# Layer 0 attention: how the rows of maxima reach the stack, products of constants near its end, and where a table of ones is loaded

## The chip, the cores and the metric

The kernel runs on one core of a Trainium2 chip. The metric is the device time of one execution in microseconds (us), taken as the median of several runs; 1 % of it is the smallest difference that the text below calls a difference.

## The reference, cut to what matters

Two transformer layers run over x of shape (4, 512, 256): modulated layer norm, attention, modulated layer norm, mixture of experts, each with a gated residual. The change lies wholly in the attention of layer 0:

```python
q, k = rope(proj(wq, bq)), rope(proj(wk, bk))          # 16 heads of 16
scores = jnp.einsum('bhqd,bhkd->bhqk', q, k) / jnp.sqrt(jnp.float32(hd))
attn = jax.nn.softmax(scores, axis=-1)
ctx = jnp.einsum('bhqk,bhkd->bhqd', attn, v)
return ctx @ wo.T + bo
```

Four batches of 512 rows with 16 heads are 64 score matrices of 512 by 512. The softmax subtracts each query's maximum.

## The kernel before, in words

`attention0` treats the 64 (batch, head) pairs in 16 groups of four heads (G0 to G15, four groups to a batch). A group is eight steps, and the loop at the end of the function writes out, for each step s, what TensorE, VectorE, ScalarE, GpSimd and SyncE do in it. Each engine then works through its own list in that order and waits on semaphores; nothing reorders it at run time.

One group runs through these stages:

- Scores (`tensor_scores`, L779): query rows by keys, for two heads at once, into two PSUM banks. The contraction has 48 rows, high and low halves of the split numbers, in partitions 0 to 47 (one head) and 64 to 111 (the other) of the tile `a_stk`. VectorE takes minus the maximum of each query (`vector_max`, L791).
- Turning the maxima round: after step 7 GpSimd splits the maxima into high and low parts (`gpsimd_ncol`, L803, L805), TensorE transposes them (`tensor_nT`, L816), ScalarE copies the result from PSUM to the tile `a_nrow` (`scalar_nrow`, L825), and GpSimd sends it by DMA to rows 48 and 49 (and 112 and 113) of `a_stk` (`gpsimd_nmax`, L835): four transfers of two rows for each group, one for each pair of heads and each half of the partitions.
- Scores again, turned (`tensor_turned`, L855): keys by query rows. The contraction now has 50 rows: rows 48 and 49 hold ones on the side of the keys and minus the maximum on the side of the queries, so that the product comes out with the maximum already taken off. The first of a group waits for the transfers (`nmax_in`). ScalarE takes the exponential (`scalar_exp`, L870) out of banks 4 and 5 in turn, so that TensorE and ScalarE hand the two banks back and forth.
- Products with the values (`tensor_pv`, L884, every second step), the division by the sums, the output projection (`tensor_out`, `tensor_last_out`, lines 127 to 129), the transposes back and the residual (`tensor_back`, `tensor_last_back`, L467).

In the loop the scores of a group stand 13 steps ahead of its turned scores; the maxima are split at step 8, transposed at step 9 and sent at step 10, and the turned scores begin at step 13. GpSimd has other work in the same list: it brings the split queries and keys of the next half batch from DRAM into `a_stk` (`gpsimd_stack`, L754, 4 transfers for each of two operands), splits rope results (L699) and the layer norm's output (L1099), and normalises (L912, L942). All transfers that GpSimd issues go through the software queue q0. SyncE issues the transfers to the DRAM tensor `stacks` (`sync_to`, L710) and four transfers of about 1.3 MB that fill the slots of the experts (`fill_slots`, L196), all on the hardware queue q1.

After the last group's scores (step 127) TensorE has only turned scores, products with values and the last projection left: the drain, steps 128 to 150. The end of the function is followed by a barrier (`barrier`, L131) in which SyncE waits for every semaphore that was ever raised and then releases all engines into the next stage.

The ones for rows 48 and 49 come by two transfers of GpSimd (L592) at the very start, ahead of its first memset.

## Time and profile before

| what | us |
|---|---|
| median of 3 runs (1404.15, 1413.9, 1414.5) | 1413.9 |
| the profiled execution | 1405.13 |
| its span, first to last instruction | 1403.8 |

The span and the execution's own time differ by 1.3 us. Layer 0's attention runs from the start to the barrier at about 331 us of the span. In the rows, the number in square brackets is the time the engine sat idle before the instruction and what released it; "PEclk" is the granted TensorE clock, where 1.00 is 2.4 GHz and 0.50 is 1.2 GHz; a DMA share of 1.00 means all 16 DMA engines busy.

### The profile page before, as it was taken

What the parts mean: (1) busy time and instruction counts of PE and PEld (TensorE: products, weight loads), DVE (VectorE), ACT (ScalarE), POOL (GpSimd) and SP (SyncE); (2) the same over time, 40 slices, a digit from 0 to 9 for tenths busy, and PEclk for the clock granted to TensorE, in tenths of its full rate; (3) what the DMA queues carried; (4) which work ended last, traced back from release to release, by engine and by line L of the source; (5) the groups of instructions that cost most, each with busy time, mean ns of one, the idle gap of its engine ahead of it and who ended that gap; (6) DMA issues with size and microseconds to landing.
All of it is one profiled execution on the core that took longest, in us unless ns stands there. A gap on an engine that the chain in (4) does not pass through costs nothing.

```text
span 1403.8 us, 22417 instructions
## 1 busy us (share of the span) xinstructions
PE 1268.4 (90%) x6405; PEld 894.8 (64%) x6405; DVE 864.1 (62%) x2629; ACT 780.9 (56%) x1911; POOL 446.8 (32%) x580
## 2 busy tenths in 40 slices
PE   5689898887889998899999999999999997999994
PEld 5434343334556776678877777777877765687773
DVE  5578877744563365675577567757666765433555
ACT  3278766653432445676666666666666653266552
POOL 5333634220435644200010015001510141455553
PEclk9699999987999999999999999999999998999997
DMA  7542617315113553044100001000100018655774
GB/s 219 134 96 47 122 35 144 88 36 209 66 39 113 160 165 110 31 156 150 58 1 1 15 7 56 1 16 1 46 16 16 2 46 333 215 158 156 211 201 137
DMA packets 79061, 133.70 MB, mean 95 GB/s; under 512 B 13772, under 2 KB 52692, under 8 KB 77276
## 3 DMA queue, kind: packets, MB, share of 16 engines
q1 hardware_dynamic: 61984, 92.13, 21.3%
q0 software_dynamic: 15712, 38.25, 10.1%
q10 hardware_dynamic: 1248, 1.90, 0.4%
q8 instruction: 56, 0.92, 0.3%
q14 instruction: 61, 0.50, 0.1%
HBM read 76.93 MB, written 60.00 MB: 98 GB/s over the span
## 4 chain that ended last, share of the span: by engine, by line
PE 64%; DVE 13%; issue 8%; POOL 5%; ACT 5%; DMA 5%; SPq 0%; DVEq 0%; POOLq 0%; ACTq 0%
PE psum L127 8%; PE psum L2009 8%; PE psum L129 8%; PE psum L128 8%; PE psum L2670 5%; PE psum L2543 4%; PE psum L1980 4%; PE psum L2716 3%; POOL results L2739 3%; PE psum L855 3%; PE psum L884 3%; PE psum L2577 2%; DVE psum L1944 2%; PE psum L779 1%; DVE a_nmax L791 1%
## 5 line engine op out<-in xcount | busy, mean ns | idle before, releaser
L791 DVE TENSOR_REDUCE a_nmax<-psum 128x2 f32<-128x1024 f32 x128 | 155.2, 1219 | 56.3 <-PE psum L779 55.2
L1955 ACT ACTIVATE a_spare<-psum,a_nmax 128x128 f32<-128x128 f32 (+3 forms) x256 | 135.0, 527 | 91.2 <-DVE a_nmax L1944 81.5
L870 ACT ACTIVATE a_et<-psum 128x512 f32<-128x512 f32 x256 | 139.2, 595 | 79.7 <-PE psum L855 76.0
L2739 POOL DMA_INDIRECT results<-r_fin,r_to x134 | 134.6, 1005 | 121.4 <-ACT r_fin L2731 58.4
L2009 PE MATMUL psum<-a_et,a_v 128*128 128x512 f32 (+3 forms) x512 | 170.1, 434 | 1.6 <-DVE a_ctx L2026 1.3
L1944 DVE CUSTOM_DVE_ANT_0 psum<-psum,a_spare 128x128 f32<-128x128 f32 (+3 forms) x256 | 127.1, 497 | 63.0 <-PE psum L129 56.5
L2670 PE MATMUL psum<-m_w,m_xT 128*128 x536 | 150.4, 403 | 0.0
L1989 ACT ACTIVATE a_et<-psum 128x128 f32<-128x128 f32 (+3 forms) x256 | 111.5, 436 | 44.3 <-PE psum L1980 41.5
L855 PE MATMUL psum<-a_stk 50*128 50x512 f32 x256 | 107.5, 490 | 21.0 <-ACT a_et L870 12.7
L127 PE MATMUL psum<-a_kT,a_q 128*128 128x128 f32 (+3 forms) x256 | 118.4, 463 | 1.3 <-ACT a_spare L1955 1.3
L1980 PE MATMUL psum<-ident,a_spare 128*128 128x128 f32 x640 | 113.0, 274 | 1.7 <-DVE a_spare L1968 1.7
L1854 POOL TENSOR_TENSOR a_kT<-a_spare,a_kT 128x512 fp32r<-128x512 f32 x12 | 15.3, 1273 | 299.3 <-ACT a_kT L1849 299.3
L2716 PE MATMUL psum<-m_w,m_hidT 128*128 (+1 forms) x346 | 103.0, 398 | 7.8 <-DVE m_hidT L2706 6.8
L1966 DVE RECIPROCAL a_rinv<-a_rsum 128x1 f32<-128x1 f32 x256 | 41.6, 162 | 110.2 <-ACT a_spare L1955 103.0
L855 PEld LDWEIGHTS psum<-a_stk 50*128 50x128 f32 x256 | 43.5, 197 | 102.3 <-ACT a_et L870 75.8
L1968 DVE TENSOR_SCALAR a_spare<-a_spare,a_rinv 128x128 f32<-128x128 f32 (+3 forms) x256 | 102.3, 400 | 9.0
L2687 DVE TENSOR_TENSOR m_hid<-m_silu,psum 128x128 f32<-128x128 f32 (+1 forms) x134 | 40.5, 302 | 103.6 <-ACT m_silu L2680 99.5
L2009 PEld LDWEIGHTS psum<-a_et,a_v 128*128 128x128 f32 x512 | 90.7, 189 | 16.7 <-DVE a_ctx L2026 2.7
L2670 PEld LDWEIGHTS psum<-m_w,m_xT 128*128 128x128 f32 x536 | 91.4, 190 | 13.3
L779 PE MATMUL psum<-a_stk 48*128 48x512 f32 x256 | 93.1, 479 | 2.9 <-DVE a_nmax L791 2.4
L2731 ACT ACTIVATE r_fin<-psum,r_to 128x256 f32<-128x256 f32 x134 | 63.4, 473 | 44.1 <-PE psum L2716 34.5
L1980 PEld LDWEIGHTS psum<-ident,a_spare 128*128 128x128 f32 x640 | 76.0, 140 | 12.7 <-ACT a_et L1989 2.5
(331 smaller groups left out, 2952.8 us busy)
## 6 DMA issues: line engine op xcount, KB each, us to landing
r_xs<-slots SPq DMA_DIRECT2D x134, 129.0 KB, 2.4
slots<-empty SPq DMA_DIRECT2D x12, 1290.0 KB, 6.5
m_w<-in_experts SPq DMA_DIRECT2D x16, 768.0 KB, 14.5
stacks<-a_qk SPq DMA_DIRECT2D x32, 256.0 KB, 3.7
a_stk<-stacks POOLq DMA_DIRECT2D x32, 256.0 KB, 5.5
r_shared_hid<-results SPq DMA_DIRECT2D x12, 512.0 KB
m_w<-in_experts SPq DMA_DIRECT2D x4, 1216.0 KB, 13.7
a_stk<-stacks POOLq DMA_DIRECT2D x32, 128.0 KB, 6.2
```

Of the source, the lines that this page charges most:

```text
L127: self.pe.matmul(out, lh, rh, start=start, stop=False, skip_group_check=True)
L128: self.pe.matmul(out, lh, rl, start=False, stop=False, skip_group_check=True)
L791: dve.tensor_reduce(nmax[:, G % 2, qt, 2 * p:2 * p + 2], psum[:, n:n + 2, :], AX.X, ALU.max, negate=True).then_inc(s_max.sem, 1)
L855: pe.matmul(psum[:, 4 + hh, :], pair[rows, 1, kt * P:(kt + 1) * P], pair[rows, 0, :], start=True, stop=True).then_inc(s_sT.sem, 1)
L870: act.activation(et[:, n % NET, 2 * p + hh, :], psum[:, 4 + hh, :], ACT.Exp).then_inc(s_e.sem, 1)
L1944: dve.tensor_tensor_reduce(psum[:, n, 0:W], psum[:, n, 0:W], mask[:, S - W:S], 1.0, BIG, ALU.add, ALU.min, nmax[:, u % NE, :]).then_inc(s_ ...
L1955: act.activation(e[:, u % NE, 0:W], psum[:, n, 0:W], ACT.Exp, bias=nmax[:, u % NE, :], scale=-1.0, accum_out=rsum[:, u % NE, :]).then_inc( ...
L1980: mm = pe.transpose(psum[:, n, c:c + P], e[:, u % NE, kt * P:(kt + 1) * P], k.ident[:, :])
L2009: mm = pe.matmul(psum[:, n, kt * P:S], v[:, b % 2, kt, h // HPG1 * HD1:(h // HPG1 + 1) * HD1], queries(i, kt), start=(kt == 0), stop=(kt = ...
L2670: mm = pe.matmul(psum[:, n, 0:2 * hid], xT[:, i % NT3, j, :], w[:, bass.ds(start_of[i] + j * 2 * hid, 2 * hid)], start=(j == 0), stop=(j = ...
L2716: mm = pe.matmul(psum[:, n, 0:D], hdT[:, i % NT2, c, :], w[0:CH, bass.ds(start_of[i] + KT * 2 * hid + c * D, D)], start=(c == 0), stop=(c ...
L2739: pool.indirect_dma_start(results[:, :], bass.IndirectOffsetOnAxis(ap=to[:, i % NI, 0:1].bitcast(U32), axis=0), ys[:, o, :], None, bounds_ ...
```

## The change

Four things change.

1. `gpsimd_nmax` on GpSimd becomes `sync_nmax` on SyncE. It issues two transfers for a group where four were, one for each half of the partitions. Each writes four rows (48 to 51, or 112 to 115) of both pairs of heads from four rows of `a_nrow`, which it reads twice (a broadcast), so 16 KB are written by each.
2. To make that right, the contraction of the turned scores goes from 50 to 52 rows. Rows 48 and 49 carry the first pair's maximum and 50 and 51 the second's; the table of ones (`pair_ones`) has ones for the pair that a row belongs to and zeros for the other. `gpsimd_ncol` writes its results in that order of columns.
3. The load of the ones, now four rows for each half (192 KB in all in place of 96 KB), moves in GpSimd's list from the start to behind the splitting of the weights.
4. `tensor_fill` adds matmuls of constants (the identity by a piece of the query weights, 128 by 128 by 512) whose result nobody reads: two in each odd step from 129 to 139, eight after the last product with values, two after the last projection, and four after the last transposes back. They end with a semaphore of their own. For their bank, TensorE waits for the last two maxima at step 128 already.

```diff
-        for row in (48, 112):
-            pool.dma_start(stk[row:row + 2, 1].rearrange("p a b c -> p (a b c)"),
-                           ins["ones"].bitcast(F32R)).then_inc(s_ones.sem, 16)
...
+        for row in (48, 112):
+            pool.dma_start(stk[row:row + 4, 1].rearrange("p a b c -> p (a b c)"),
+                           ins["ones"].bitcast(F32R)).then_inc(s_ones.sem, 16)
...
-        def gpsimd_nmax(G):
-            pool.wait_ge(*nrow_ready[G])
-            for p in range(2):
-                pair = of(G, p)
-                for hh in range(2):
-                    row = 2 * (2 * p + hh)
-                    pool.dma_start(pair[64 * hh + 48:64 * hh + 50, 0, :],
-                                   nrow[row:row + 2, G % 2, :]).then_inc(s_nmax[G % 2].sem, 16)
+        def sync_nmax(G):
+            sp.wait_ge(*nrow_ready[G])
+            first = 2 * (G % 2)
+            for hh in range(2):
+                sp.dma_start(stk[64 * hh + 48:64 * hh + 52, 0, G // 2 % NH, first:first + 2, :].bitcast(F32),
+                             nrow[4 * hh:4 * hh + 4, G % 2, :].bitcast(F32).unsqueeze(1).broadcast_to([4, 2, S])
+                             ).then_inc(s_nmax[G % 2].sem, 16)
...
-            pair, rows = of(G, p), slice(64 * hh, 64 * hh + 50)
+            pair, rows = of(G, p), slice(64 * hh, 64 * hh + 52)
...
+        def tensor_fill(n, bank):
+            for _ in range(n):
+                mm = pe.matmul(psum[:, bank, :], ident_r[:, :], w_hi[:, 0:S], start=True, stop=True)
+            mm.then_inc(s_fill.sem, 1)
+            s_fill.up()
...
+                    tensor_fill(4, LAST_BANKS[0])
+            if s == 8 * NG:
+                for u in (8 * NG - 2, 8 * NG - 1):
+                    pe.wait_ge(*max_done[u])
+            if 8 * NG <= s < 8 * NG + EXP_AT and (s - 8 * NG) % 2:
+                tensor_fill(2, LAST_BACK[1])
+            if s == 8 * NG + EXP_AT + 2:
+                tensor_fill(8, LAST_BACK[1])
+            if s == PER_BATCH * (B - 1) + LAST_OUT[-1][-1]:
+                tensor_fill(2, LAST_BACK[1])
```

GpSimd's list around the maxima of G6, before (`a_ncol` are the split maxima, `a_stk<-a_nrow` the rows of maxima, `a_stk<-stacks` the next operands):

```order
L803 CAST a_ncol<-a_nmax 128x4x4 [waits dve_max,pe_nT]
L805 TENSOR_TENSOR a_ncol<-a_nmax,a_ncol 128x4x4 [waits pool_ncol]
L835 DMA a_stk<-a_nrow 2x512 [waits act_nrow]
L835 DMA a_stk<-a_nrow 2x512 x3
L754 DMA a_stk<-stacks 16x2048 [waits dma_qk10]
L754 DMA a_stk<-stacks 16x2048
L754 DMA a_stk<-stacks 32x2048 x2
```

The same place of GpSimd's list in the change:

```order
L804 CAST a_ncol<-a_nmax 128x4x2x2 [waits dve_max,pe_nT]
L806 TENSOR_TENSOR a_ncol<-a_nmax,a_ncol 128x4x2x2 [waits pool_ncol]
L754 DMA a_stk<-stacks 16x2048 [waits dma_qk10]
L754 DMA a_stk<-stacks 16x2048
L754 DMA a_stk<-stacks 32x2048 x2
```

The four transfers and their wait for ScalarE are gone from between the split and the next operands.

SyncE's list over the same groups (G4 to G6) in the change, where before only the rows of L710 stood:

```order
L834 DMA a_stk<-a_nrow 4x2x512 [waits act_nrow]
L834 DMA a_stk<-a_nrow 4x2x512
L710 DMA stacks<-a_qk 32x4x512 [waits pool_qk_lo]
L710 DMA stacks<-a_qk 32x4x512 x3
L834 DMA a_stk<-a_nrow 4x2x512 [waits act_nrow]
L834 DMA a_stk<-a_nrow 4x2x512
L710 DMA stacks<-a_qk 32x4x512 [waits pool_qk_lo]
L710 DMA stacks<-a_qk 32x4x512 x3
L834 DMA a_stk<-a_nrow 4x2x512 [waits act_nrow]
L834 DMA a_stk<-a_nrow 4x2x512
```

The transfers of the maxima now stand in one row with those to `stacks`, each group's behind the earlier ones.

TensorE's list in the drain, two of its steps before (`a_stk` alone are turned scores, `a_et,a_v` products with values):

```order
L855 MATMUL psum<-a_stk 128x512 [waits act_e] x4
L884 MATMUL psum<-a_et,a_v 32x512 [waits act_e]
L884 MATMUL psum<-a_et,a_v 32x512 x3
L855 MATMUL psum<-a_stk 128x512 [waits dma_nmax1,act_e] x2
```

and the same in the change:

```order
L855 MATMUL psum<-a_stk 128x512 [waits act_e] x2
L995 MATMUL psum<-a_w_hi,a_ident_r 128x512 x2
L855 MATMUL psum<-a_stk 128x512 [waits act_e] x2
L884 MATMUL psum<-a_et,a_v 32x512 [waits act_e]
L884 MATMUL psum<-a_et,a_v 32x512 x3
L855 MATMUL psum<-a_stk 128x512 [waits dma_nmax1,act_e] x2
```

The two products of constants stand between the turned scores of an odd step and those of the even step behind it, which wait for ScalarE.

## Rows read from the trace of the kernel before

**Rows 1.** The page, part 1: busy time, share of the span, instructions of each engine.
```profile
PE 1268.4 (90%) x6405; PEld 894.8 (64%) x6405; DVE 864.1 (62%) x2629; ACT 780.9 (56%) x1911; POOL 446.8 (32%) x580
```
**Rows 2.** Waits of TensorE, 0 to 460 us: total, times, longest.
```profile
PE psum L855 <- DMA a_stk<-a_nrow: 8.2, 7, 2.3
```
**Rows 3.** Timeline, G7: start, duration, engine, instruction, idle before.
```profile
169.45 0.57 ACT L825 ACTIVATE a_nrow<-psum 8x512 fp32r<-8x512 f32 x1
...
170.32 2.10 POOL L835 DMA_DIRECT2D a_stk<-a_nrow  x4 [1.74 <-ACT a_nrow L825]
...
175.55 0.76 PE L855 MATMUL psum<-a_stk 50*128 50x512 f32 x1 [2.33 <-DMA a_stk<-a_nrow]
...
181.92 0.54 PE L127 MATMUL psum<-h_hi_a,a_w_hi 128*128 128x512 f32 x1
```
**Rows 4.** Timeline, G3, the same place one batch earlier.
```profile
113.87 0.47 PE L855 MATMUL psum<-a_stk 50*128 50x512 f32 x1 [0.41 <-ACT a_et L870]
...
117.66 0.50 PE L127 MATMUL psum<-h_hi_a,a_w_hi 128*128 128x512 f32 x1
```
**Rows 5.** The tile a_nrow, issue to landing: first G7's four transfers, then G3's.
```profile
DMA to landing us min/median/max: 2.7/3.2/3.5
...
DMA to landing us min/median/max: 1.6/1.6/1.6
```
**Rows 6.** Stretches of 2 us: busy time of each engine, PEclk, DMA share, GB/s.
```profile
170.00:172.00 2.00, 1.84 (x12) 0.85 (x12) 2.00 (x3) 1.93 (x5) 1.68 (x4) 1.00 1.04 197
172.00:174.00 2.00, 1.22 (x10) 0.16 (x8) 1.42 (x2) 2.00 (x5) 1.71 (x2) 1.00 0.22 17
...
240.00:242.00 2.00, 1.31 (x5) 0.69 (x6) 0.07 (x1) 0.45 (x1) 0.00 (x0) 0.51 0.00 0
```
**Rows 7.** SyncE's transfers: one issue (timeline), then size and median us to landing.
```profile
331.35 0.42 SPq L1323 DMA_DIRECT2D r_room<-in_before  x1
...
r_room<-in_router SPq DMA_DIRECT2D x1, 8.0 KB, 1.7
...
stacks<-a_qk SPq DMA_DIRECT2D x32, 256.0 KB, 3.7
```
**Rows 8.** Timeline of TensorE in the drain.
```profile
298.96 1.93 PE L884 MATMUL psum<-a_et,a_v 128*32 128x512 f32 x8
...
303.57 1.93 PE L884 MATMUL psum<-a_et,a_v 128*32 128x512 f32 x8
...
308.18 1.93 PE L884 MATMUL psum<-a_et,a_v 128*32 128x512 f32 x8
...
313.82 1.07 PE L884 MATMUL psum<-a_et,a_v 128*32 128x512 f32 x8
...
316.06 0.99 PE L855 MATMUL psum<-a_stk 50*128 50x512 f32 x2 [0.74 <-ACT a_et L870]
...
316.98 1.92 PE L884 MATMUL psum<-a_et,a_v 128*32 128x512 f32 x16
```
**Rows 9.** Stretches of 2 us in the drain, columns as in rows 6.
```profile
298.00:300.00 2.00, 2.00 (x10) 0.48 (x9) 0.00 (x0) 1.38 (x3) 1.99 (x4) 0.52 0.07 8
...
322.00:324.00 2.00, 0.00 (x0) 0.00 (x0) 1.23 (x2) 0.63 (x1) 0.00 (x0) 0.50 0.01 4
```
**Rows 10.** Timeline, two products of 128 by 128 by 512 back to back.
```profile
312.43 0.39 PE L128 MATMUL psum<-a_ctx,a_wo_hi 128*128 128x512 f32 x1
...
312.66 0.39 PE L129 MATMUL psum<-a_ctx,a_wo_lo 128*128 128x512 f32 x1
```
**Rows 11.** The start, timeline: ScalarE's and GpSimd's first long waits.
```profile
12.38 1.83 ACT L568 ACTIVATE a_w_hi<-a_et 128x512 fp32r<-128x512 f32 x3 [3.80 <-DMA a_et<-in_w_qkv]
...
21.18 1.29 POOL L699 TENSOR_TENSOR a_qk<-a_et,a_qk 128x512 fp32r<-128x512 f32 x1 [3.15 <-ACT a_qk L690]
```
**Rows 12.** Timeline, the end of the stage.
```profile
328.06 1.97 PE L467 MATMUL psum<-ident,a_oT 128*128 128x128 f32 x8 [0.91 <-DVE a_oT L1000]
...
330.07 0.69 DVE L479 TENSOR_TENSOR x_nat<-x_nat,psum 128x512 f32<-128x512 f32 x1 [0.17 <-PE psum L467]
```

More of the change, by code:

```diff
@@ L589, in attention0 @@
         small = s_small.up(16)
-        s_ones = k.sem("dma_ones")
-        for row in (48, 112):
-            pool.dma_start(stk[row:row + 2, 1].rearrange("p a b c -> p (a b c)"),
-                           ins["ones"].bitcast(F32R)).then_inc(s_ones.sem, 16)
-            ones_in = s_ones.up(16)
         for j in range(n_w, len(staged)):
@@ L616, in attention0 @@
         bias_ready = s_const.up()
+        s_ones = k.sem("dma_ones")
+        for row in (48, 112):
+            pool.dma_start(stk[row:row + 4, 1].rearrange("p a b c -> p (a b c)"),
+                           ins["ones"].bitcast(F32R)).then_inc(s_ones.sem, 16)
+            ones_in = s_ones.up(16)
         def tensor_bias():
@@ L795, in gpsimd_ncol @@
         def gpsimd_ncol(G):
-            pairs = ncol[:, G % 2, :, 0:2 * GROUP0].rearrange("p t (h x) -> p t h x", x=2)
-            hi, lo = pairs[:, :, :, 0], pairs[:, :, :, 1]
+            halves = ncol[:, G % 2, :, 0:2 * GROUP0].rearrange("p t (h n x) -> p x t n h", h=2, x=2)
+            hi, lo = halves[:, 0], halves[:, 1]
+            neg = nmax[:, G % 2].rearrange("p t (n h) -> p t n h", h=2)
             if G == 0:
@@ L802, in gpsimd_ncol @@
             pool.wait_ge(*max_done[8 * G + 7])
-            pool.tensor_copy(hi, nmax[:, G % 2]).then_inc(s_ncol.sem, 1)
+            pool.tensor_copy(hi, neg).then_inc(s_ncol.sem, 1)
             pool.wait_ge(*s_ncol.up())
-            pool.tensor_tensor(lo, nmax[:, G % 2], hi, ALU.subtract).then_inc(s_ncol.sem, 1)
+            pool.tensor_tensor(lo, neg, hi, ALU.subtract).then_inc(s_ncol.sem, 1)
             ncol_ready[G] = s_ncol.up()
@@ L826, in scalar_nrow @@
             late.free[nT_bank[G]] = nrow_ready[G] = s_nrow.up()
-        def gpsimd_nmax(G):
-            pool.wait_ge(*nrow_ready[G])
-            for p in range(2):
-                pair = of(G, p)
-                for hh in range(2):
-                    row = 2 * (2 * p + hh)
-                    pool.dma_start(pair[64 * hh + 48:64 * hh + 50, 0, :],
-                                   nrow[row:row + 2, G % 2, :]).then_inc(s_nmax[G % 2].sem, 16)
-                    nmax_in[G] = s_nmax[G % 2].up(16)
+        def sync_nmax(G):
[5 more added lines that the diff above has]
+                             ).then_inc(s_nmax[G % 2].sem, 16)
+                nmax_in[G] = s_nmax[G % 2].up(16)
         sT_done, e_done = {}, {}
@@ L988, in tensor_last_out @@
                 o_done[b, m] = s_o.up()
+        s_fill = k.sem("pe_fill")
+        def tensor_fill(n, bank):
[3 more added lines that the diff above has]
+            s_fill.up()
         def tensor_last_back(half):
@@ L1241, in gpsimd @@
                 gpsimd_ncol(G)
-            for G, r in groups(s, NT_AT + 1):
-                gpsimd_nmax(G)
             for G, r in groups(s, CTX_AT):
@@ L1255, in sync @@
         def sync(s):
+            for G, r in groups(s, NT_AT + 1):
+                sync_nmax(G)
             for b, i in ahead(s, (QK_AT[1] + 4, QK_AT[3] + 4)):
@@ L3098, in rope_table, with pair_ones @@
     return np.broadcast_to(table[None, None, :, None], (2, 2, HD0 // 2, HALF0, 3, S)).reshape(P, 3, S)
+def pair_ones():
+    ones = np.zeros((2, 2, 3, HALF0 // 2, 2, S), np.float32)
+    for n in range(2):
+        ones[n, :, :, :, n] = 1.0
+    return ones.reshape(4, -1)
 def causal_mask():
@@ L3147, in lay_out @@
         "w0_o": k_tiles(wo_rows), "b0_o": a["L0_attn_bo"].reshape(KT, P).T,
-        "rope": rope_table(), "ones": np.ones((2, 3 * HALF0 * S), np.float32), "mask": causal_mask(),
+        "rope": rope_table(), "ones": pair_ones(), "mask": causal_mask(),
         "w1_q": wq1, "w1_kv": k_tiles(a["L1_attn_w_kv"]), "w1_d": k_tiles(a["L1_attn_w_dense"]),
```

## The prediction

> **What bounds the kernel now.** I read the page first. TensorE is busy for 90 % of the span [rows 1], so time is won where TensorE waits, or where it runs at half its clock. Next came TensorE's waits over the first 460 us, which hold the whole stage that the change touches. One line there belongs to the change: the turned scores (L855) waited for the rows of maxima 7 times in 16 groups, 8.2 us in all, the longest 2.3 us [rows 2]. The timeline shows how such a wait comes about. In G7, ScalarE has the row ready at 169.45 + 0.57 = 170.02. GpSimd begins to issue at 170.32 and needs 2.10 us for four transfers; TensorE goes on at 175.55, after 2.33 us of idling [rows 3]. In G3, the same place one batch earlier, there was no wait for the transfer, only 0.41 us for ScalarE [rows 4]. The difference is the landing: 1.6 us from issue in G3, 2.7 to 3.5 us in G7 [rows 5]. By the table of stretches the DMA engines were full until 172 us in G7 and still at 0.22 until 174 [rows 6]; that traffic is GpSimd's own on q0, the next operands, issued ahead of the maxima.
>
> The wait has a second price. After it, TensorE ran at half its clock: from the first turned score to the first product with the weights it took 181.92 − 175.55 = 6.37 us in G7 [rows 3], against 117.66 − 113.87 = 3.79 us in G3 [rows 4]. G7 has four transposes back (L467) between, about half a microsecond at the full clock (an estimate, four of the eight that take 1.97 us at half the clock [rows 12]). That leaves 6.37 − 3.79 − 0.5 = 2.1 us. G11 is a second such place: 0.51 granted from 240 us [rows 6]. In the drain the clock falls once more, at 298 us [rows 9], and there nobody waits long: TensorE and ScalarE hand two banks back and forth, and TensorE idles a little each time, 0.74 us at 316.06 [rows 8].
>
> **The change part by part.** *Transfers of maxima.* A group's last row lands before at 0.30 us of reaction + 3 × 0.52 us (the fourth issue) + 1.6 us = 3.5 us after ScalarE is done [rows 3, 5]. In the change I take 0.1 us of reaction, one issue of 0.42 us, and a landing of 1.7 us for a small transfer of SyncE, 2.2 us together [rows 7]. The trace shows no transfer of SyncE from one tile to another. The nearest rows are that one of 8 KB and the 3.7 us of the 64 KB pieces that go to DRAM [rows 7]; I take the smaller, since these are 16 KB and stay on the chip. So the rows come about 1.3 us sooner. That is more than the longest of the waits except those that also stood behind other traffic, and these leave q0. All 8.2 us go: TensorE's next need, ScalarE's bank, was free in G7 at the end of the preceding products. Bounds: from 8.2 gained to a loss, which the last rival prices.
>
> What stands behind SyncE's new wait is its own next issue to `stacks` or a fill of slots. Those come some steps later in the list and are not waited for by anyone within a microsecond; ahead of it stand the transfers to `stacks` three steps earlier. GpSimd loses 2.1 us of issuing and a wait in each group, all of it off the path; its next operands start sooner. I count nothing for that.
>
> *Half clock after the long waits.* Two stretches at 2.1 us would give 4.2 us if both vanish. The clock also fell at 298 us without any such wait, so it can fall elsewhere instead. I take half, 2.1 us; bounds 0 and 4.2.
>
> *Contraction of 52 rows, order of columns.* The same instructions with the same number of columns and elements: nothing, with no cover needed.
>
> *Products of constants in the drain.* One costs 0.23 us at the full clock (312.66 − 312.43 [rows 10]), two cost 0.46 us. They stand where TensorE waits 0.74 us for ScalarE [rows 8], so the twelve of the odd steps are hidden as long as the clock is full. If it stays full through the drain, a pair of steps takes 316.98 − 313.82 = 3.16 us in place of 4.61 us (303.57 − 298.96 and 308.18 − 303.57) [rows 8]: 2 × 1.45 = 2.9 us, and about 0.2 us for each of the first three projection products that run at half the clock behind 308.18. Sum 3.5 us. If the clock falls all the same, two products cost 0.8 us and no longer fit into every gap; the second rival prices that.
>
> *The eight, the two and the four at the end.* The eight (1.8 us) run after the last products with values, while ScalarE and VectorE finish the last group; nothing waits for them. Before, TensorE idled there, and the clock was at half from 322 us on [rows 9]. Whether eight keep it up until the projection starts about 4 us later, I can't tell. If they do, the six projection products and the eight transposes run at the full clock, 6 × 0.2 + 0.9 = 2.1 us sooner. If not, the last four (about 1.7 us at half the clock) end behind VectorE's last residual: transposes end at 328.06 + 1.97 = 330.03, the four at 331.7, the residual at 330.07 + 0.69 = 330.76 [rows 12], and the barrier waits for all semaphores, so 0.9 us later. I take 0; bounds −2.1 and +0.9.
>
> *Ones.* At the start GpSimd's two issues go from a time when GpSimd and the DMA engines are loaded to behind the bias, where GpSimd then idles 3.15 us up to 21.18 [rows 11]; that hides the two issues, some 1.1 us. The first turned score, which needs them, comes only at step 13. ScalarE waited 3.80 us for the first weights at 12.38 [rows 11], behind the loads that 96 KB no longer join: 0.3 us (96 KB at the order of 300 GB/s), bounds 0 and 0.5.
>
> **Sum.** 8.2 + 2.1 + 3.5 + 0 + 0.3 = 14.1 us. The profiled execution took 1405.1, so 1391.0. Of the four executions known, two lie at 1404 to 1405 and two at 1414, and the median is 8.8 above the profiled one. I carry half of that: 1391.0 + 4.4 = 1395.4, say 1395.
>
> **Rivals.** *The traffic, not the queue.* If the maxima of G7 and G11 are late because the DMA engines are full (1.04 until 172 us [rows 6]) and not because they stand behind the operands in q0, a transfer of SyncE is late too. Then those two groups win only the 1.3 us of issue: 8.2 − 2 × (2.3 − 1.3) = 6.2, the half clock stays, and the sum is 6.2 + 3.5 + 0.3 = 10.0: 1405.1 − 10.0 + 4.4 = 1399.5. For it speaks that 172 us is just when G7's would land; against it that G7's landed only at 175.4, when the engines had been nearly idle for over a microsecond. The Trainium skill (DMA: Bandwidth & Descriptors, "Issuing engines are not separate DMA queues") says that transfers of all issuing engines end on the same 16 engines and interleave, so that another issuer only saves the time of issuing; by that rule this rival is right. The rows up to 172 us agree with it, those behind don't.
>
> *The clock falls in the drain nevertheless.* Then the 3.5 us don't come, the twelve cost up to 12 × 0.4 = 4.8 us, of which the gaps cover about half (2.4 us), and the end adds 0.9: 8.2 + 2.1 + 0.3 − 2.4 − 0.9 = 7.3: 1402.2. For it: the clock fell at 298 us out of 2 us in which TensorE idled only in pieces. Against it: the same pattern at 313 to 317 us ran at the full clock [rows 8].
>
> *ScalarE is late next.* In G3 TensorE waited 0.41 us for ScalarE though the maxima had come [rows 4]. If that shows in all seven groups, 7 × 0.4 = 2.8 us less: 1398.2.
>
> *Slower.* If a transfer of SyncE from tile to tile lands like the pieces to DRAM, 3.7 us [rows 7], a group's rows come 0.1 + 0.4 + 3.7 = 4.2 us after ScalarE, 0.7 us later than now, and all 16 groups wait: 11 us, and with perhaps six more stretches at half the clock 6 × 2.1 = 13 us. Less the 3.5 us of the drain that is 20 us: about 1425. It decides once the landing exceeds 3.0 us.
>
> **How the numbers follow.** I give the forecast 0.47, the traffic 0.18, the drain 0.17, ScalarE 0.10 and the slow transfer 0.08. About 1 %, 14 us from the median of 1413.9, is what a measurement can tell from no change: the bound is 1399.8. Of the forecast three quarters lie below it, of the traffic half, of the drain a third, of ScalarE's half: 0.35 + 0.09 + 0.06 + 0.05 = 0.55 for faster, 0.08 for slower, the rest the same. The best of all terms (8.2 + 4.2 + 3.5 + 2.1 + 0.5 = 18.5 us from 1405.1) is 1386.6; chance in the clock's stretches takes me to 1383. The upper end is the weakest gain seen from the higher executions, 1413.9 − 7.3 = 1406.6, say 1408.
>
> **What would show it.** Right: in TensorE's waits the line of L855 for `a_nrow` is under 2 us; SyncE's transfers land in 1.6 to 2.2 us; PEclk is 1.00 at the places of G7 and G11 and from the last scores to the last turned score; a pair of steps in the drain takes 3.2 us. Wrong: that line stays above 6 us; SyncE's landing is above 3 us; the products of constants run at 0.43 us and stand at the end of TensorE's gaps; the barrier is released behind the last of them.

## The result, and the profile after

Over 22 executions of each kernel the median went from 1411.6 to 1407.9 us: 3.7 us, a ratio of 0.9963 (95 % interval 0.9945 to 0.9982, which is 2.5 to 7.8 us). That no change at all came of it lies outside the interval, but a quarter of a per cent is less than the 1 % that this text calls a difference, and the time lies far above the 1395 that was forecast. The profiled execution of the changed kernel took 1403.09 us (span 1401.8), that of before 1405.13 (span 1403.8). By their spans the two profiles differ by 2.0 us. Here and below, ratios leave out the slow executions (more than 1.5 % above the fastest of the same kernel), and medians hold all.

The spans hide what happened inside. This table sets the same moments of the two traces side by side; a row of maxima is ready at the start of its `a_nrow` line plus its duration, and a barrier is released at SyncE's next load of router weights.

| moment (us from the start) | before | changed | lead |
|---|---|---|---|
| G0's row ready | 65.20 | 68.22 | 3.0 behind |
| G6's row ready | 155.93 | 162.47 | 6.5 behind |
| G12's row ready | 253.35 | 250.93 | 2.4 ahead |
| G15's row ready | 296.68 | 293.19 | 3.5 ahead |
| ScalarE's last exponential | 317.68 | 309.60 | 8.1 ahead |
| first barrier | 330.94 | 321.08 | 9.9 ahead |
| second barrier | 1163.47 | 1156.37 | 7.1 ahead |
| end | 1403.8 | 1401.8 | 2.0 ahead |

The stage first loses 6.5 us and then gains 16.4, and behind its barrier 7.8 of the 9.9 disappear again. First the places that the prediction named. TensorE's waits over the first 460 us, the line that answers to [rows 2]:

```profile
PE psum L855 <- DMA a_stk<-a_nrow: 1.1, 2, 0.8
```

Stretches of the changed kernel that answer to [rows 6, 9] (PEclk, DMA share and GB/s stand last):

```profile
170.00:172.00 2.00, 1.33 (x8) 0.72 (x8) 2.00 (x3) 1.56 (x4) 0.00 (x0) 1.00 1.17 148
172.00:174.00 2.00, 1.72 (x13) 0.52 (x13) 1.55 (x3) 1.94 (x5) 1.11 (x4) 1.00 1.13 193
240.00:242.00 2.00, 1.97 (x16) 0.75 (x8) 1.22 (x2) 1.04 (x3) 0.00 (x0) 1.00 0.02 3
298.00:300.00 2.00, 2.00 (x13) 0.68 (x13) 0.90 (x3) 1.10 (x3) 0.00 (x0) 1.00 0.00 0
322.00:324.00 2.00, 0.90 (x6) 0.42 (x5) 1.93 (x8) 0.98 (x2) 0.00 (x0) 1.00 0.64 120
```

The clock is granted in full where it had been halved at 240, 298 and 322 us. From 30 us to the first barrier the clock was at half for 73.8 us before and for 44.4 us in the changed kernel. A faster transfer is the smaller reason for the gain. Here is G14, the timeline of before and then of the changed kernel:

```profile
282.20 0.57 ACT L825 ACTIVATE a_nrow<-psum 8x512 fp32r<-8x512 f32 x1
...
286.35 0.46 PE L855 MATMUL psum<-a_stk 50*128 50x512 f32 x1 [0.76 <-DMA a_stk<-a_nrow]
```
```profile
278.84 0.57 ACT L826 ACTIVATE a_nrow<-psum 8x512 fp32r<-8x512 f32 x1
...
279.43 1.32 SPq L834 DMA_DIRECT2D a_stk<-a_nrow  x2
...
282.49 0.47 PE L855 MATMUL psum<-a_stk 52*128 52x512 f32 x1 [0.25 <-DMA a_stk<-a_nrow]
```

From the row to the first turned score it took 286.35 - 282.77 = 3.58 us, and now 282.49 - 279.41 = 3.08: SyncE gains 0.5 us in a group that waits for nothing else, not the 1.3 that the prediction took. Two issues take 1.32 us, where the prediction counted one of 0.42. The long waits went too: G7's first turned score had begun 5.5 us behind its row [rows 3] and now begins 4.1 us behind it, with no wait. What changed there is when the operands of the next half batch go. GpSimd's issues around G6, before and then changed:

```profile
156.23 2.10 POOL L835 DMA_DIRECT2D a_stk<-a_nrow  x4 [4.24 <-ACT a_nrow L825]
158.32 6.01 POOL L754 DMA_DIRECT2D a_stk<-stacks  x12
```
```profile
158.78 2.00 POOL L754 DMA_DIRECT2D a_stk<-stacks  x4 [0.26 <-DMA stacks<-a_qk]
165.41 3.86 POOL L754 DMA_DIRECT2D a_stk<-stacks  x8 [4.64 <-PE psum L855]
```

Before, all twelve transfers of operands go behind G6's maxima (row ready at 155.93), and the last one lands 3.6 us after G7's row. In the changed kernel four of them go ahead of G6's row (162.47), and the last of the twelve lands 0.7 us before G7's row (176.61). The DMA engines are nearly idle when G7's maxima go out (DMA share 0.30, then 0.01):

```profile
174.00:176.00 2.00, 2.00 (x18) 1.09 (x16) 1.95 (x3) 1.89 (x4) 1.16 (x1) 1.00 0.30 53
176.00:178.00 2.00, 1.53 (x14) 0.50 (x6) 2.00 (x3) 2.00 (x5) 0.80 (x1) 1.00 0.01 2
```

At G11 it is the same: the last operands landed 3.3 us after the row, and now 1.3 us before it.

The drain and the end of the changed kernel, answering to [rows 8, 12]:

```profile
305.67 1.07 PE L884 MATMUL psum<-a_et,a_v 128*32 128x512 f32 x8
...
307.33 0.73 PE L995 MATMUL psum<-a_w_hi,a_ident_r 128*128 128x512 f32 x2
...
308.81 1.50 PE L884 MATMUL psum<-a_et,a_v 128*32 128x512 f32 x12
```
```profile
318.80 1.09 PE L467 MATMUL psum<-ident,a_oT 128*128 128x128 f32 x8 [0.53 <-DVE a_oT L1009]
319.49 1.28 DVE L479 TENSOR_TENSOR x_nat<-x_nat,psum 128x512 f32<-128x512 f32 x2 [0.75 <-PE psum L467]
319.65 1.18 PE L995 MATMUL psum<-a_w_hi,a_ident_r 128*128 128x512 f32 x4
...
321.08 0.36 SPq L1340 DMA_DIRECT2D r_room<-in_router  x1
```

A pair of steps takes 308.81 - 305.67 = 3.14 us. The eight transposes take 1.09 us in place of 1.97, and the last four products end at 320.83, beside VectorE's last residual (320.77).

Now the two places that lose. The start, of before and then of the changed kernel:

```profile
9.22 0.16 DVE L342 TENSOR_TENSOR ln_work<-ln_work 128x4 f32<-128x4 f32 x1
9.42 0.73 DVE L350 TENSOR_SCALAR xn_a<-x_nat,ln_mean_var,ln_work 128x256 f32<-128x256 f32 x2
```
```profile
8.53 1.65 ACT L568 ACTIVATE a_w_hi<-a_et 128x512 fp32r<-128x512 f32 x3
...
9.22 3.76 POOL L574 TENSOR_TENSOR a_w_lo<-a_et,a_w_hi 128x512 fp32r<-128x512 f32 x3 [3.60 <-ACT a_w_hi L568]
9.26 1.25 DVE L342 TENSOR_TENSOR ln_work<-ln_work 128x4 f32<-128x4 f32 x1
10.55 2.59 DVE L350 TENSOR_SCALAR xn_a<-x_nat,ln_mean_var,ln_work 128x256 f32<-128x256 f32 x2
```

Without the ones ahead of them the weights land early: ScalarE starts at 8.53, not at 12.38 [rows 11]. So GpSimd splits them while VectorE normalises, and each of VectorE's operations lasts as long as one of GpSimd's three, 3.76 / 3 = 1.25 us. The first piece of h starts at 15.19 us (12.38 before).

And G0, before and then changed:

```profile
65.49 2.08 POOL L835 DMA_DIRECT2D a_stk<-a_nrow  x4 [2.33 <-ACT a_nrow L825]
...
67.56 1.99 POOL L754 DMA_DIRECT2D a_stk<-stacks  x4
...
69.84 0.39 PE L855 MATMUL psum<-a_stk 50*128 50x512 f32 x1
```
```profile
66.98 1.98 POOL L754 DMA_DIRECT2D a_stk<-stacks  x4 [0.56 <-DMA stacks<-a_qk]
...
68.25 1.52 SPq L834 DMA_DIRECT2D a_stk<-a_nrow  x2
...
73.94 0.47 PE L855 MATMUL psum<-a_stk 52*128 52x512 f32 x1 [2.44 <-DVE a_turned L675]
```

Before, the next operands were queued behind the maxima; now GpSimd is free to send them first. The maxima are issued into that traffic, and TensorE starts 73.94 - 68.22 = 5.7 us behind the row after a new wait of 2.44 us. Before, the maxima had landed 3.4 us behind the row, and TensorE came to them without a wait, 69.84 - 65.20 = 4.6 us behind it. The profile names VectorE as the releaser of that wait, which had long been done; with the operands held back (G0's order, below) TensorE starts ahead of that very operation.

### The profile page after: what moved, and what is told of

It is laid out like the page before. It is cut to its first block, busy times and chain, and to the rows that moved or that the text cites. A ratio compares the mean times of both kernels' runs of the same rounds, so it can differ in the third digit from the quotient of the medians.

```text
span 1401.8 us, 22438 instructions
## 1 busy us (share of the span) xinstructions
PE 1268.2 (90%) x6431; PEld 896.4 (64%) x6431; DVE 868.7 (62%) x2629; ACT 779.1 (56%) x1911; POOL 411.3 (29%) x516
## 4 chain that ended last, share of the span: by engine, by line
PE 67%; DVE 14%; issue 7%; ACT 5%; DMA 3%; POOL 3%; another core or an unknown queue 0%; DVEq 0%; SPq 0%; ACTq 0%; POOLq 0%
PE psum L127 8%; PE psum L129 8%; PE psum L2028 8%; PE psum L128 8%; PE psum L2689 6%; PE psum L2735 4%; PE psum L1999 4%; PE psum L2562 4%; PE psum L855 3%; PE psum L884 3%; PE psum L2596 2%; POOL results L2758 2%; DVE psum L1963 2%; PE psum L779 2%; DVE a_nmax L791 1%
## 5 line engine op out<-in xcount | busy, mean ns | idle before, releaser
L855 PE MATMUL psum<-a_stk 52*128 52x512 f32 x256 | 104.6, 475 | 14.0 <-ACT a_et L870 10.3
L2735 PE MATMUL psum<-m_w,m_hidT 128*128 (+1 forms) x346 | 103.3, 398 | 10.3 <-DVE m_hidT L2725 9.0
L855 PEld LDWEIGHTS psum<-a_stk 52*128 52x128 f32 x256 | 42.2, 189 | 92.6 <-ACT a_et L870 77.6
L2689 PEld LDWEIGHTS psum<-m_w,m_xT 128*128 128x128 f32 x536 | 91.4, 190 | 13.3
L1999 PEld LDWEIGHTS psum<-ident,a_spare 128*128 128x128 f32 x640 | 76.1, 140 | 13.5 <-issue 3.5
```

Source lines behind the costliest of these rows:

```text
L855: pe.matmul(psum[:, 4 + hh, :], pair[rows, 1, kt * P:(kt + 1) * P], pair[rows, 0, :], start=True, stop=True).then_inc(s_sT.sem, 1)
L1999: mm = pe.transpose(psum[:, n, c:c + P], e[:, u % NE, kt * P:(kt + 1) * P], k.ident[:, :])
L2689: mm = pe.matmul(psum[:, n, 0:2 * hid], xT[:, i % NT3, j, :], w[:, bass.ds(start_of[i] + j * 2 * hid, 2 * hid)], start=(j == 0), stop=(j = ...
L2735: mm = pe.matmul(psum[:, n, 0:D], hdT[:, i % NT2, c, :], w[0:CH, bass.ds(start_of[i] + KT * 2 * hid + c * D, D)], start=(c == 0), stop=(c ...
```

## The experiments

Kernels under one heading were timed against before together, on one chip; the first, second and fourth heading ran on one chip, the third and fifth on another, the last on a third. "Cut" kernels end behind the first barrier with one store of x and leave out everything else behind it, so that differences of the stage are not lost in the spread of the other 1070 us:

```diff
         attention0(k)
         k.barrier()
-        with ExitStack() as early:
...
+        k.sp.dma_start(out.rearrange("b (t p) d -> p (b t) d", p=P), k.x[:, :, :]).then_inc(k.sem("dma_store").sem, 16)
+        k.sem("dma_store").up(16)
```

**Both kernels again, unchanged.**

> The kernel before, once more, unchanged: how much of its first profile repeats. If the stage of layer 0's attention is as repeatable as its instructions are fixed (theory A), the first barrier (SyncE's wait for the router's input) falls within 1.5 us of 330.9, with the clock at half again behind the long waits of G7 and G11 and in the drain, and the seven waits of the turned scores again sum to 7 to 9 us. If the first profile was a chance one (theory B), the barrier differs by 4 us or more, or the half-clock stretches stand in other places. From the barrier to the end before took 1403.8 - 330.9 = 1072.9 us; theory A says that this part, whose instructions the change does not touch, varies by several us from one execution to the next.

> The changed kernel, once more, unchanged. Theory A: the first barrier again at 321 (within 1.5 us), and the rest, 1401.8 - 321.1 = 1080.7 us in the first profile, varies by several us; its mean should be that of the kernel before (1072.9 in one profile), so that 7.8 us given back there was chance. Theory B (the later stages really lose time after an earlier start): the rest is again 1078 to 1083, while the kernel before shows 1071 to 1075.

Before took 1412.71 us with its barrier at 331.91, the clock again at half behind G7, near G11 and in the drain. Near G11 it fell at 233.9 us, ahead of G11's row (238.31), and no wait for the maxima followed; the waits of the turned scores for the maxima sum to 6.0 us, not to the 7 to 9 that were expected. The changed kernel took 1402.11 with its barrier at 320.16. So the barriers repeat within 1 us (theory A), and the stage's gain in these two pairs is 10 to 12 us. Behind the barrier before took 1079.5 us (1072.9 in the first profile) and the changed kernel 1080.6 (1080.7), so most of the 7.8 us that the first pair gives back there was chance. What did not repeat is the end of before: from the second barrier on it took 247.7 us, and 240.35 in the first profile. In the ten profiles of whole kernels taken behind the first pair this part took 243.3 to 249.5 us. The first profile of before was some 7 us luckier there than the next one, and it was the one that the prediction started from.

**The ones: early again, or moved alone.**

> The changed kernel with the two loads of ones (4 rows each) back in their old place, ahead of the weights. Theory (collision at the start): in the changed kernel the weights land sooner, GpSimd splits them while VectorE does the norm, and VectorE's operations take several times as long. Undone, ScalarE's first copy of a weight starts at 12.4 (8.5 in the changed kernel), VectorE's h_a at 12.4 (15.2), its last piece of h at 15.3 (17.4), the first barrier comes 2 to 5 us sooner than 321.1, and the ratio to before is about 0.994 (0.9963 for the changed kernel). Rival (the start is made up for later, since the groups run at ScalarE's or TensorE's pace): h is early again, but the barrier stays within 1 us of 321, and the ratio at 0.996.

```diff
         small = s_small.up(16)
+        s_ones = k.sem("dma_ones")
+        for row in (48, 112):
+            pool.dma_start(stk[row:row + 4, 1].rearrange("p a b c -> p (a b c)"),
```

The start did not go back to that of before. In this profile TensorE gets its first operands at 13.51 us (6.50 before), h_a starts at 21.15, the barrier stands at 330.26. TensorE's first line, then landings (KB each, median us):

```profile
13.51 3.58 PE L230 MATMUL psum<-silu_c,a_turned 128*128 128x4 f32 x16 [13.51 <-DMA a_turned<-in_wmod]
```
```profile
a_turned<-in_wmod SPq DMA_DIRECT2D x2, 256.0 KB, 8.2
...
a_stk<-in_ones POOLq DMA_DIRECT2D x2, 96.0 KB, 10.4
```

The ones have doubled with the change (four rows, 96 KB in place of 48 each), and here they and the modulation's weights land late together. That the larger ones hold the weights up is not shown: one profile of the cut kernel of before, with the smaller ones, had late weights too, at 10.72 us. And this was the slowest of 12 executions (1413.9; median 1404.4), so the late landing need not come every time. The ratio, 0.9938 (0.9906 to 0.997), holds both the theory's 0.994 and the rival's 0.996.

> The kernel before with nothing but its two loads of ones (2 rows each) moved behind the weights. Theory (collision): VectorE's h_a at about 15.2 (12.4 before), the last piece of h 2 us later than before, the first barrier 2 to 5 us later than 330.9, ratio 1.0015 to 1.0035. Rival (made up for later): barrier within 1 us, ratio 1.000. My prediction's own step said 0.3 us sooner, 0.9998.

```diff
-        for row in (48, 112):
-            pool.dma_start(stk[row:row + 2, 1].rearrange("p a b c -> p (a b c)"),
...
         bias_ready = s_const.up()
+        for row in (48, 112):
+            pool.dma_start(stk[row:row + 2, 1].rearrange("p a b c -> p (a b c)"),
```

Ratio 1.0002 (0.9967 to 1.0038). VectorE's operations are stretched as in the changed kernel and h_a starts at 15.10, but G0's row is ready at 64.94 (65.20 and 66.00 in the profiles of before) and the barrier comes at 332.11 (330.94, 331.91). In this profile the start's delay is made up for by G0, as the rival has it, and my theory of a cost of 2 to 5 us at the barrier finds no support. The ratio's interval, some 5 us to either side, can't rule it out.

**The stage alone, and its halves.**

> The kernel before, cut off behind the first barrier: layer 0's attention alone, and then one store of x; both layers' experts and layer 1's attention are left out. It is the base for the three kernels beside it, which are cut at the same place: differences between them are differences of the stage, without the other 1070 us and their spread. Expected: 331 us to the barrier and some 10 to 20 us for the store. Theory A (the stage repeats, and the spread of whole runs comes from the later stages): its executions lie within 4 us of each other. Theory B (the spread sits in this stage): they spread by 10 us or more, as whole runs do.

> The changed kernel, cut off behind the first barrier in the same way (layer 0's attention and one store of x; the rest is left out). Theory A: the median is 10 us (8 to 12) below the cut kernel of before, as the two pairs of profiles show (331 and 332 to 321 and 320), so what whole runs lack against that is lost in the later stages. Theory B: the profiles caught good executions of the stage, and the medians differ by only 4 to 6 us. By my prediction's sum it would be 14.

Before 344.2 us (340.8 to 353.4), changed 330.9 (330.3 to 336.9). As ratios to the whole of before: 0.2437 (0.2423 to 0.2451) and 0.2350 (0.2344 to 0.2357), a difference of 0.0087 x 1407.85 = 12.2 us. The stage's gain is real, and near the 14.1 of the sum, though not by the sum's terms alone, as the table shows. The cut kernel of before spreads over 12.6 us, so a good part of the spread of whole runs sits in this stage (theory B); the changed one spreads over 6.7.

> The changed kernel without the products of constants and without the two waits for the last maxima that stand with them, cut off behind the first barrier (the rest is left out). Theory A (the products keep the clock up in the drain and at the end): the clock falls to half between the last scores and the barrier, and the stage takes 4 to 6 us longer than that of the changed kernel, while it still gains 4 to 6 us against before by the maxima's transfers. My prediction's terms: 3.5 us longer. Rival (the transfers alone did it, the clock of the drain follows from their waits): within 1 us of the changed kernel.

```diff
-            if s == 8 * NG:
-                for u in (8 * NG - 2, 8 * NG - 1):
-                    pe.wait_ge(*max_done[u])
-            if 8 * NG <= s < 8 * NG + EXP_AT and (s - 8 * NG) % 2:
-                tensor_fill(2, LAST_BACK[1])
...
-                tensor_fill(8, LAST_BACK[1])
...
-                    tensor_fill(4, LAST_BANKS[0])
```

Median 337.3, in two groups: 327.6 and 328.4, and four from 337.3 to 339.1. The profile caught a short one: from G15's row to ScalarE's last value 16.3 us at the full clock, the same 16.4 as with the products. So in this drain, where the clock stayed up by itself, the products would have saved nothing and cost nothing; the median is 6.4 us shorter with them.

> The changed kernel with one wait added at the start: GpSimd splits the first weights only when VectorE has made its four normalised tiles (cut off behind the first barrier, the rest is left out). Theory (GpSimd's operations hold VectorE up): VectorE's operations of the norm take 0.16 and 0.37 us each again (1.25 and 1.3 in the changed kernel), h_a starts at 12.4 or sooner (15.2), the first product with weights at 16.7 (18.7), and the stage ends 2 to 4 us sooner than the changed kernel's. Rival (VectorE is slow there because of the DMA's writes, or the start is made up for later): VectorE's operations stay long, or the barrier does not move by 1 us.

```diff
+        pool.wait_ge(norm.s_xn.sem, TT)
         for j in range(n_w):
             scalar_stage(j)
             gpsimd_stage(j)
```
```profile
9.07 0.16 DVE L342 TENSOR_TENSOR ln_work<-ln_work 128x4 f32<-128x4 f32 x1
9.27 0.73 DVE L350 TENSOR_SCALAR xn_a<-x_nat,ln_mean_var,ln_work 128x256 f32<-128x256 f32 x2
```
```profile
11.45 3.72 POOL L574 TENSOR_TENSOR a_w_lo<-a_et,a_w_hi 128x512 fp32r<-128x512 f32 x3 [5.84 <-DVE xn_a L350]
```

With GpSimd held back VectorE is quick again, though the loads are where they were: GpSimd, not the DMA's traffic, had stretched it. The stage has 329.1 us in the median, and its ratio 0.2333 (0.2324 to 0.2342) lies 2.4 us below that of the changed kernel.

**Whole and stage side by side.**

> The changed kernel, whole and unchanged, timed again beside the two cut kernels of this call, so that whole and stage are compared under the same conditions. Theory A (given back): the whole gains 3 to 6 us against before, though the stage gains 10 to 13; the 1070 us behind the barrier take 6 to 9 us more. Theory B (the first comparison's size was an accident of the executions in it): the whole gains as much as the stage, 9 to 13 us, ratio 0.991 to 0.9935.

> The kernel before, cut off behind the first barrier (the rest left out), again. It should repeat 341 to 346 us in its fastest executions, with single ones up to 353. The difference to the cut changed kernel beside it is the stage's gain; 10 to 13 us is expected by both theories.

> The changed kernel, cut off behind the first barrier (the rest left out), again: 330 to 332 us, nearly all executions within 2 us of each other, since the products of constants keep the clock from falling in the drain.

> The whole changed kernel with GpSimd's splitting of the first weights held until VectorE has made its four normalised tiles. The cut version gained 1.9 us in the median (2.4 to 3.3 in its fastest executions) against the cut changed kernel. If the start's gain reaches the end, this is 2 us below the changed kernel beside it (0.9986 of it); if it is given back like the rest, within 1 us of it.

The whole gained 10.9 us of medians (1417.4 to 1406.4; ratio 0.9934, 0.9905 to 0.9963), the stage 0.0103 x 1417.37 = 14.6 us (348.8 to 332.9). Here theory B is right, and the intervals of 0.9963 and 0.9934 overlap. The median of before differs from comparison to comparison, 1407.9 to 1417.4; that of the changed kernel lies at 1405.0 to 1407.9. The held start gave 0.9926 (0.9895 to 0.9956), 1407.6 us: no gain of the whole that shows.

**The halves in the whole kernel.**

> The changed kernel, whole and unchanged, beside its two halves in this call. The first comparison gave 0.9963, the second 0.9934. Theory A (the gain is near 10 us and the first comparison caught a good spell of before): 0.991 to 0.994. Theory B (near 4 us): 0.996 to 0.998.

> The whole changed kernel without the products of constants and the two waits beside them: the maxima's transfers, the order of columns and the moved ones alone. In the cut kernels this half made 6.9 us of the 13.2 (344.2 to 337.3), and its executions fell into two groups, 328 and 337 to 339. Theory A (whole runs carry the stage's gain through): 5 to 7 us below before, ratio 0.995 to 0.9965. Theory B (given back later): within 3 us, ratio above 0.998. My prediction's terms for this half: 8.2 + 2.1 + 0.3 = 10.6 us.

> The kernel before with the products of constants and their two waits alone; the transfers stay on GpSimd and the ones at the start. Theory A: the clock stays up in the drain, the last scores to the last value take 16.4 us (18.6 to 23.8 in profiles of before), and the whole is 3 to 6 us below before, ratio 0.9955 to 0.998. Rival (the products only help when the maxima come in time too, since the last group's waits let the clock fall first): ratio 0.999 to 1.001. My prediction's terms: 3.5 us.

The second has the edit of the cut kernel without products, the third is before with these lines, and what they call, added:

```diff
+                    tensor_fill(4, LAST_BANKS[0])
+            if s == 8 * NG:
+                for u in (8 * NG - 2, 8 * NG - 1):
+                    pe.wait_ge(*max_done[u])
+            if 8 * NG <= s < 8 * NG + EXP_AT and (s - 8 * NG) % 2:
+                tensor_fill(2, LAST_BACK[1])
...
+                tensor_fill(8, LAST_BACK[1])
```

The whole change: 0.9965 (0.9931 to 1.0000), 6.1 us of medians. The transfers' half: 0.9984 (0.9951 to 1.0017). The products' half: 0.9973 (0.994 to 1.0006). Summed they make the whole, but each interval holds 1, and the theories are not told apart by the times. The profiles say more. Before with the products, behind G11's wait (stretches, PEclk third from the end):

```profile
242.00:250.00 8.00, 7.43 (x28) 3.23 (x28) 4.29 (x5) 3.41 (x7) 0.00 (x0) 0.50 0.49 165
250.00:260.00 10.00, 9.38 (x38) 3.58 (x36) 5.38 (x6) 4.69 (x9) 3.09 (x7) 0.50 0.01 1
260.00:270.00 10.00, 9.20 (x36) 3.00 (x33) 5.67 (x6) 5.01 (x10) 0.00 (x0) 0.50 0.40 133
270.00:280.00 10.00, 9.56 (x40) 3.66 (x43) 5.70 (x7) 5.11 (x10) 4.12 (x8) 0.50 0.02 3
```

TensorE is busy for more than nine tenths and the clock stays at half, for 41 us in all; the barrier came at 337.14. All six profiles with the maxima on GpSimd have the half clock behind G7 and near G11, there for 6.8 to 41 us. Near G11 it began at the wait for the maxima in four of them, and ahead of G11's row in two, without such a wait. The 14 with SyncE's transfers have it at neither place. But in six of the 14 it begins 3.9 to 7.0 us ahead of G15's row and lasts 3.4 to 20.5 us, as it does there in one of the six. And the changed kernel without the products, in its drain:

```profile
290.00:300.00 10.00, 9.25 (x36) 3.01 (x28) 2.48 (x7) 5.32 (x10) 1.90 (x4) 0.50 0.02 3
300.00:310.00 10.00, 9.25 (x34) 3.42 (x31) 3.83 (x19) 4.34 (x8) 0.62 (x1) 0.50 0.00 0
```

From G15's row to the last exponential it took 21.6 us. Without the products that stretch took 18.6 to 23.8 us in six profiles of seven (16.3 in the seventh); with them 16.4 to 17.1 in eleven of thirteen, and 18.5 and 19.8 in two in which a half clock that began ahead of the drain reached well into it. By these counts they lower the chance of a fall, and they are no guard against one that has begun.

**G0's order.**

> The changed kernel, cut off behind the first barrier (the rest left out), as the base for the kernel beside it: 330 to 333 us in the median, as in the two earlier calls. In its profile the first turned score of G0 starts 5 to 7 us after its rows are ready, with a wait of 1 to 4 us.

> The changed kernel with one wait added on GpSimd: the operands of the third batch go out only when G0's rows of maxima have landed, as they stood behind them on GpSimd's queue before the change (cut off behind the first barrier, the rest left out). Theory (traffic: in the changed kernel these operands are sent 1 to 2 us ahead of G0's rows, on the same 16 engines, and make them late): G0's first turned score starts 3.1 to 3.6 us after its rows (5.2 to 7.1 in the changed kernel, 3.5 to 4.6 in before), and G2's row is ready 1 to 3 us sooner; the stage is 1 to 3 us shorter if that carries through. Rival (SyncE's rows are late in G0 because they stand behind SyncE's own transfers to the stacks): the time from the row to the first turned score stays above 5 us, and nothing is gained.

> The whole changed kernel with the same wait. If the stage's gain reaches the end: 1 to 3 us below the changed kernel, a ratio to before of 0.990 to 0.995. If the early lag is made up for in the groups behind it, as the held start was: within 1 us of the changed kernel.

```diff
+            if s == NT_AT + 2:
+                pool.wait_ge(*nmax_in[0])
             for b, i in ahead(s, (19, 26)):
                 gpsimd_stack(2 * b, i)
```
```profile
64.36 0.59 ACT L826 ACTIVATE a_nrow<-psum 8x512 fp32r<-8x512 f32 x1 [0.82 <-PE psum L817]
64.97 1.53 SPq L834 DMA_DIRECT2D a_stk<-a_nrow  x2
68.39 1.97 POOL L754 DMA_DIRECT2D a_stk<-stacks  x4 [4.84 <-DMA a_stk<-a_nrow]
...
68.88 0.63 PE L855 MATMUL psum<-a_stk 52*128 52x512 f32 x1
```

The maxima are in by 68.39, 3.4 us behind the row, and TensorE does not wait for them: it was the operands sent ahead, not SyncE's queue. G2's row comes at 97.75 us, against 102.74 in the cut changed kernel beside it, and G6's at 157.42 against 162.44. The first score follows after 3.9 us in the cut kernel, for other reasons than the maxima. Cut, the ratio is 0.2321 (0.2304 to 0.2339; it rests on two of six executions) against 0.2351 (0.2337 to 0.2366) for the changed kernel; in medians it is not shorter (331.7 to 330.1), so that the stage's gain stays open. In the profile the clock fell at 285 us, and the drain took 19.8 us against 16.4. The whole has 0.9977 (0.9949 to 1.0006), 1405.2 us; it shows no gain over the changed kernel's own ratios.

## Why the prediction was wrong

*The waits and the half clock behind them.* 8.2 + 2.1 = 10.3 us were predicted. From G6's row to G12's the changed kernel takes 9.0 us less (97.42 to 88.46), and from G12's to G15's 1.1 less (43.33 to 42.26): 10.1 us. The size and the place are right; the reason is not shown. In the prediction the maxima escape a queue on which the operands stand ahead of them. But with SyncE's transfers those operands had landed before the rows of G7 and G11 were ready, in all 14 profiles; with GpSimd's they landed 2.1 to 3.7 us after them, in all six. So at these two places the maxima met neither a full queue nor traffic, because the operands go earlier, for which the prediction counted nothing. No run keeps the operands late there with the maxima on SyncE, so queue and traffic are not told apart, and that the size came out is in part luck. The transfer itself was mis-sized: reaction, issue and landing of SyncE, 2.2 us in the prediction, come to about 3 us, as TensorE starts 3.1 us behind G14's row. The first rival needed the clock to stay at half at G7 and G11, which it nowhere did; but in six of the 14 it fell ahead of G15's row instead, the "elsewhere" for which the prediction took off half. The waits for the maxima themselves, 8.2 us in the first profile, sum to 4.9 to 8.2 us in the six with GpSimd's transfers and to 0.2 to 2.7 in the 14 with SyncE's.

*ScalarE late, a slow transfer.* Neither came. TensorE's waits of L855 for ScalarE over the first 460 us went from 12.7 us to 10.3, in part because products of constants now stand in these gaps; without the products they are 12.0 and 12.2 us in two profiles, still no more than before. And the rows come 0.5 us sooner, not later.

*The drain.* 3.5 us predicted, 21.0 - 16.4 = 4.6 measured in the first pair. The second rival, in which the clock falls all the same, came about in two profiles of thirteen.

*The end.* Taken at 0 with a bound of 2.1 us gained: from the last exponential to the barrier 13.3 - 11.5 = 1.8 us gained in the first pair, with the clock up to the barrier. Of the 13 profiles with the products seven show these 11.5 us. In the other six the clock fell on the way, and it took 12.5 to 13.8 us, as the seven without products took 12.5 to 13.6. So the eight kept the clock up in about half of the profiles.

*The failed step: the lag of the first groups.* "I count nothing for that" stood for GpSimd's next operands, which start sooner, and 0.3 us of gain for the ones. In the first pair of profiles the ones' place and the earlier operands go with 3.0 us lost up to G0 and 3.5 us from there to G6, and in the second pair with 1.3 and 2.2. The operands that start sooner count on both sides: they get in the way of G0's maxima and out of the way of G7's and G11's. Both collisions are shown: undone, VectorE's operations and G0's maxima are prompt again. What they cost at the end is not: neither undoing moved the whole kernel by an amount that its interval of some 4 us to either side can show, and the ones moved alone cost nothing at the barrier in their one profile. The first rival's mechanism, traffic that makes a transfer of another engine late, was right at G0, where it was not looked for. The rule of the Trainium skill (DMA: Bandwidth & Descriptors, "Issuing engines are not separate DMA queues"), that transfers of all engines interleave on the same 16, agrees with G0's 5.7 us. The stretched operations at the start agree with another rule of the Trainium skill (SBUF — State Buffer, "Who interferes with whom"): VectorE and GpSimd share a port pair that one instruction holds to its end. VectorE's 1.25 us is just the length of one of GpSimd's operations.

*The second failed step: the base.* The sum was taken from one execution of before, and half of the gap to the median was carried. The first profile's part behind the second barrier was 5 to 9 us shorter than in nine of the ten later profiles, and 2.9 in the tenth; the changed kernel's was 245.4. The base is still the smaller part of the miss: it stood for a median of 1405.1 + 4.4 = 1409.5 us where 1411.6 came out, 2.1 us, and the gain was 3.7 in place of 14.1, 10.4 us.

*The third: time behind the barrier.* It was held to be unchanged. From the first to the second barrier it takes 831.8 to 832.9 us in the four profiles with GpSimd's transfers and 833.0 to 836.8 in the eight with SyncE's: 832.4 and 834.7 in the mean, 2.3 us given back. The loss goes with the transfers' half, products or not: 835.1 us in the one profile with the transfers alone, 832.9 in the one with the products alone. It also goes with the clock. Between the barriers TensorE's clock was at half for 33 to 37 us in the four and for 32 to 47 in the eight, 35.8 and 40.7 in the mean; if half the clock costs half of that time, the 4.8 us more are 2.4 us (an estimate). The loss begins in the router's part, some 37 us behind the barrier, where VectorE waits 3.3 us in each of the four and 3.7 to 5.0 in the eight. That wait in the first profile of before and of the changed kernel:

```profile
DVE r_fin L2589 <- PE psum L2577: 3.3, 1, 3.3
```
```profile
DVE r_fin L2608 <- remote: 4.9, 1, 4.9
```

What "remote" stands for the profile doesn't tell, and why the wait or the clock should follow the transfers stays open.

*What is left.* The whole gains 3.7, 10.9 and 6.1 us in its three comparisons. The first pair's 9.9 us at the barrier less the 2.3 behind it are 7.6 us (an estimate), which lies inside the intervals of all three: 2.5 to 7.8, 5.2 to 13.5 and 0 to 9.7. So the comparisons need not contradict each other; none of them holds 14.1. The stage alone gains more when it is cut off, 12.2 and 14.6 us, and why is not settled. Before itself has medians from 1407.9 to 1417.4 us: 1414.5 and 1417.4 on the chip of the first, second and fourth heading, 1407.9 to 1411.2 on the other two. Its time goes with its mean granted clock: of the 29 executions timed beside the halves the shortest, 1403.7 us, had 0.953, and the longest, 1427.7, had 0.930. That fits a kernel which removes places where the clock may fall and gains most where it falls for long; no run tests it.

## What to carry to other kernels

When a transfer leaves a queue, look at what stood behind it: those transfers now go first. Their traffic meets the moved one at places where it had been alone, and is over at others where it had been in the way. Cost a stage by its own landmarks, in at least two profiles of before, since one execution's luck in another stage can be larger than the whole change. And a load that is moved out of the way lets its neighbours start sooner, on engines that then run side by side with others for the first time.

## What was not expected of the hardware

Once the granted clock had fallen behind a wait of 2.3 us, it stayed at half for 6.8 us at G7 and for 41 us at G11 of the same execution (before with the products), with TensorE busy for 92 to 96 % of the second stretch. Ahead of G15's row TensorE had the same four waits of 0.24 to 0.65 us in all 14 profiles with SyncE's transfers, and the clock fell behind them in six and stayed up in eight. Two of SyncE's issues took 1.32 us at G14 and 1.52 at G0, 0.66 and 0.76 us each, more than GpSimd's 2.10 / 4 = 0.52 [rows 3]. And VectorE's operation on 128 by 4 numbers took 1.25 us in place of 0.16 beside GpSimd's.
